# Windowed attention in six layers: the subtraction of the row maximum moves from VectorE to two TensorE matmuls into PSUM

**Trace summary.** How to read it: one execution, slowest core, us unless ns; L and a number is a source line. 1 busy time by engine, 2 the same in 40 slices (tenths; PEclk the granted TensorE clock), 3 DMA queues, 4 the chain that set the end, 5 groups by cost and what they waited for, 6 DMA issues and landing times.

```text
span 3775.6 us, 118356 instructions
## 1 busy us (share of the span) xinstructions
PE 3438.1 (91%) x46324; PEld 2804.6 (74%) x46324; DVE 3247.9 (86%) x4952; ACT 2026.9 (54%) x3948; POOL 2271.1 (60%) x1505
## 2 busy tenths in 40 slices
PE   4776999998899998899998899998999998999998
PEld 3555777777777777777777777777777777777776
DVE  4787999995999995999995999995999985999985
ACT  2333566653566653566653566653566653566653
POOL 2333766663766663766663766663766663766662
PEclk9787999999999999999998999999999999999998
DMA  1001000001000001000001000000000001000000
GB/s 42 8 6 33 1 0 0 0 0 30 1 0 0 0 0 30 1 0 0 0 0 30 1 0 0 0 0 30 1 0 0 0 0 30 1 0 0 0 0 23
DMA packets 41695, 25.21 MB, mean 7 GB/s; under 512 B 18316, under 2 KB 40080, under 8 KB 40848
## 3 DMA queue, kind: packets, MB, share of 16 engines
q1 hardware_dynamic: 41616, 23.99, 2.2%
HBM read 21.88 MB, written 2.10 MB: 6 GB/s over the span
## 4 chain that ended last, share of the span: by engine, by line
PE 51%; DVE 20%; issue 15%; ACT 11%; DVEq 1%; POOL 1%; SPq 0%; DMA 0%; ACTq 0%; POOLq 0%
PE banks L561 41%; DVE t L1026 6%; DVE banks L1017 5%; ACT sq L469 5%; PE banks L693 5%; PE banks L682 3%; ACT prob L473 3%; DVE ssq L1037 1%; ACT sq L465 1%; PE banks L615 1%; DVE x_l L933 1%; DVE x_nm L920 1%; DVE t L1011 1%; DVE xf L1043 1%; PE banks L806 1%
## 5 line engine op out<-in xcount | busy, mean ns | idle before, releaser
L359 POOL TENSOR_TENSOR rinv<-rinv,neghalf 128x16 f32<-128x16 f32 x384 | 1123.9, 2927 | 32.1
L465 ACT ACTIVATE sq<-banks 128x512 f32<-128x512 f32 x384 | 230.3, 600 | 973.1 <-PE banks L561 973.1
L369 POOL TENSOR_TENSOR qk<-t,rinv 128x1024 f32<-128x1024 f32 x384 | 732.1, 1907 | 31.9 <-DVE t L1026 2.2
L561 PE MATMUL banks<-wqkv_hi,xs_hi 128*128 128x512 f32 (+1 forms) x1536 | 598.4, 390 | 65.1 <-DVE t L1026 40.0
L357 POOL TENSOR_SCALAR rinv<-ssq 128x16 f32<-128x16 f32 x384 | 96.3, 251 | 794.2 <-DVE ssq L1037 794.2
L1011 DVE TENSOR_TENSOR t<-banks,tab 128x1024 f32<-128x1024 f32 x384 | 470.2, 1224 | 92.4 <-ACT sq L469 68.1
L561 PE MATMUL banks<-wqkv_hi,xs_lo 128*128 128x512 f32 (+1 forms) x1536 | 526.0, 342 | 0.0
L561 PE MATMUL banks<-wqkv_lo,xs_hi 128*128 128x512 f32 (+1 forms) x1536 | 525.8, 342 | 0.0
L1037 DVE TENSOR_REDUCE ssq<-sq 128x16 f32<-128x1024 f32 x384 | 464.2, 1209 | 19.2 <-ACT sq L469 19.2
L1026 DVE TENSOR_TENSOR t<-banks,t 128x1024 f32<-128x1024 f32 x384 | 470.5, 1225 | 1.0
L1017 DVE TENSOR_TENSOR banks<-banks,tab 128x1024 f32<-128x1024 f32 x384 | 469.9, 1224 | 0.6
(11 more groups left out here) (124 smaller groups left out, 6496.7 us busy)
## 6 DMA issues: line engine op xcount, KB each, us to landing
wcur<-in_L_ffn_Wqkv_dram SPq DMA_DIRECT2D x6, 1536.0 KB, 6.4
wcur<-in_L_ffn_Wo_dram SPq DMA_DIRECT2D x6, 512.0 KB, 7.3
xr<-in_x_dram SPq DMA_DIRECT2D x4, 512.0 KB, 6.5
ctxs<-in_ctx_dram SPq DMA_DIRECT2D x32, 64.0 KB, 1.7
out_dram<-xr SPq DMA_DIRECT2D x8, 256.0 KB, 2.4
wcur<-in_L_ffn_W_dram SPq DMA_DIRECT2D x6, 341.0 KB
wcur<-in_L_ffn_W_dram SPq DMA_DIRECT2D x6, 128.0 KB
wcur<-in_L_ffn_b_dram SPq DMA_DIRECT2D x30, 0.5 KB
```

The lines of the kernel that those rows point to most:

```text
L359: pool.tensor_tensor(rinv[:, k, :, :], rinv[:, k, :, :], neghalf[:, :].rearrange("p (a b) -> p a b", a=2), ALU.pow).then_inc(S("a_rinv"), 1)
L369: pool.tensor_tensor(qk[:, k, :, :, :], t1[:, k, :, :, :], rinv[:, k, :, :].unsqueeze(3).to_broadcast([P, 2, HH, DH]), ALU.mult).then_inc( ...
L465: act.activation(sq[:, k, 0, :, :], src[:, 0, :].rearrange("p (h d) -> p h d", d=DH), ACT.Square).then_inc(S("a_sq_q"), 1)
L561: return pe.matmul(dst, a, b, start=start, stop=stop, skip_group_check=True)
```

**Starting point.**

- time, median of 3 runs: 3775.24 us
- profiled execution, its time / its span: 3777.93 us / 3775.6 us
- granted TensorE clock, mean share of full: 0.962
- PE (matmul) busy: 3438.1 us, 91%
- DVE (VectorE) busy: 3247.9 us, 86%
- POOL (GpSimd) busy: 2271.1 us, 60%
- ACT (ScalarE) busy: 2026.9 us, 54%
- chain that ended last: PE 51%, DVE 20%, issue 15%, ACT 11%

**Reference program.**

```python
def local_attention(q, k, v):                     # q, k: l2-normed, scaled, rotated
    ...
    sim = jnp.einsum('bhwie,bhwje->bhwij', bq, bk2) * QK_SCALE
    sim = jnp.where(mask, -jnp.finfo(sim.dtype).max, sim)
    attn = jax.nn.softmax(sim, -1)
    out = jnp.einsum('bhwij,bhwje->bhwie', attn, bv2)
    return out.reshape(b, h, n, d)
...
for i in range(DEPTH):                            # DEPTH = 6
    x = attn_layer(shift_tokens(x), Wqkv[i], q_scale[i], k_scale[i], Wo[i]) + x
    x = ffn_layer(shift_tokens(x), ln_g[i], ln_b[i], W1[i], b1[i], W2[i], b2[i]) + x
```

**Modification.** After the scores, TensorE adds the negated row maximum to them in PSUM: per unit two matmuls of a new fp32r identity with `negmax` (now fp32r) broadcast along the keys. They are put into the projection, between q's three matmuls and k's three. VectorE no longer subtracts, and takes the row maximum of unit n+1 after the reciprocal and ahead of the multiplication that makes `o`. ScalarE's exponential reads the scores from PSUM.

```diff
-        negmax = sb("negmax", [P, 2, PAIRS])
+        negmax = sb("negmax", [P, 2, PAIRS], fp32r)
+        identr = sb("identr", [P, P], fp32r)
...
+            act.activation(identr[:, :], ident[:, :], ACT.Copy).then_inc(S("identb_ready"), 1)
...
             def exps(n):
                 act.wait_ge(S("a_sub"), n)
-                act.activation(prob[:, :, :, :], prob[:, :, :, :], ACT.Exp).then_inc(S("a_exp"), 1)
+                act.activation(prob[:, :, :, :].rearrange("p r h k -> p h r k"),
+                               SB_[:, :, 0:PAIRS * SEQ].rearrange("p h (r k) -> p h r k", k=SEQ), ACT.Exp).then_inc(S("a_exp"), 1)
...
-            def project(l, t, par, half, dst):
+            def project(l, t, par, half, dst, between=None):
...
                 for n, done in enumerate(("a_q", "a_k")):
+                    if n == 1 and between is not None:
+                        between()
                     mm(dst[:, n, :], xs_hi[:, par, 0:P], part(wqkv_hi, n), stop=False)
...
-                                   start=False, stop=r == PAIRS - 1)
+                                   start=False, stop=False)
                 m.then_inc(S("a_s"), 1)
+
+            def subtract_max(n):
+
+                pe.wait_ge(S("a_max"), n)
+                for h in range(2):
+                    m = mm(SB_[:, h, 0:PAIRS * SEQ], identr[:, :],
+                           negmax[:, h, :].unsqueeze(2).to_broadcast([P, PAIRS, SEQ]), start=False)
+                m.then_inc(S("a_sub"), 1)
...
                     pe.wait_ge(S("a_sum"), n + 3)
-                    project(l, 2 * i + k // 2 + 2, k // 2 % 2, k % 2, QB)
+                    project(l, 2 * i + k // 2 + 2, k // 2 % 2, k % 2, QB, lambda: subtract_max(n + 1))
+                elif within(i, k, 1):
+                    subtract_max(n + 1)
...
                 scores(l * UNITS + 1, l * OUTS)
+                subtract_max(l * UNITS + 1)
...
-            def less_max(n):
-                dve.wait_ge(S("a_max"), n)
-
-                dve.wait_ge(S("a_ptr"), n - 1)
-                dve.tensor_tensor(prob[:, :, :, :].rearrange("p r h k -> p h r k"), SC,
-                                  negmax[:, :, :].unsqueeze(3).to_broadcast([P, 2, PAIRS, SEQ]), ALU.add).then_inc(S("a_sub"), 1)
-
...
                 dve.reciprocal(rl[:, :, :, :], OUT[:, :, :, DH:DH + 1]).then_inc(S("a_rl"), 1)
+                if within(i, k, 1):
+                    row_max(n + 1)
                 dve.wait_ge(S("a_rl"), n)
                 dve.tensor_tensor(o[:, :, :, :].rearrange("p r h d -> p h r d"), OUT[:, :, :, 0:DH],
                                   rl[:, :, :, :].to_broadcast([P, 2, PAIRS, DH]), ALU.mult).then_inc(S("a_o"), 1)
-                if within(i, k, 1):
-                    row_max(n + 1)
-                    less_max(n + 1)
...
                 row_max(one)
-                less_max(one)
```

More of the change, by code:

```diff
@@ L567, in _ @@
             pe.wait_ge(S("wxT"), 1)
-            pe.wait_ge(S("identb_ready"), 1)
+            pe.wait_ge(S("identb_ready"), 2)
             def x_transpose(t, i, k):
```

**Predicted.** The prediction took a serial loop through the one projection buffer to bound the attention steps. It added 360 x 0.28 = 101 us for projecting steps and 4 us for layer starts, predicting 3880 us, range 3835 to 3915 us.

**After the run.** Change in run time: +3.2%.

The changed kernel takes 3895.5 us, the median of its runs, against 3773.81 us for the kernel before beside it: the ratio is 1.0316, with a 95% interval of 1.03 to 1.0333, and the medians differ by 121.7 us. One of its four runs took 6410.01 us, a slow execution, and the ratio leaves it out. The profiled execution took 3896.26 us, with a span of 3894.4 us and a mean granted clock of 0.961 (0.962 before).

The account below looks back on a forecast made before the run.

Parts of the forecast that it names:

- a loop through the projection buffer sets the step: Attention steps: a serial loop through the one projection buffer bounds them; its six matmuls take 1.68 us.
- VectorE's gain becomes idle time: VectorE ahead of a product waiting for ScalarE's square: the removed 0.691 us subtraction runs beside the loop and gains nothing.
- The rival, that VectorE sets the step: Attention steps: about half of VectorE's 0.69 us comes off each of 378 steps, about 3645 us; chance of faster 0.1.
- two matmuls in the projection cost 0.23 us a step: Between q and k: two matmuls of 256 columns, following each other by 0.11 us, add about 0.23 us of projection.
- the wait for the maximum: Before the new matmuls: row maximum ends about 0.1 us after q's matmuls in every second step; 0.28 us a step with matmuls.
- the starts of the layers cost 4 us in all: Starts of the 6 layers: 4 us more, on top of 101 us for the projecting steps.

**Why the prediction was right, and where its terms were off.**

The change made the kernel slower, 3773.81 to 3895.5 us, because it put two TensorE matmuls and a wait for the row maximum between the matmuls of q and of k. There they delay a serial loop that was already the limit: projection, ScalarE's square of k, VectorE's products and their sum, and only then the next projection into the same buffer. With the two matmuls moved behind k's, and everything else of the change kept, the kernel took 3777.58 us. In every second step the longest chain goes from the projection along TensorE's own transposes and scores to the next projection instead; both ways hold the projection, and no run shows which of the two alone would set the step.

- That a loop through the projection buffer sets the step, and that VectorE's gain becomes idle time: right. With the subtraction left out on every engine the kernel took 3759.52 us, 13.9 us less, where VectorE had some 265 us less to do; its idle time ahead of the first product grew from 13.9 to 50.6 us in a stretch of 500 us in which 38.0 us of subtraction had gone. The forecast put no gain at all there. What there was came mostly after a layer's last projection, where that loop no longer runs: the stretch from the last unit's product to the next layer's first fell from 107.57 to 105.08 us in the first layer. The rival, that VectorE sets the step, would have given some 130 us or more. VectorE was busy 434.2 of 500 us in the kernel before, from 600 to 1100 us, all the same. The Trainium skill, "Perfetto Trace Analysis", section "Identifying the Most-Contended Engine", takes the occupancy of VectorE as the measure for naming the engine to optimize first; here 265 us of VectorE's work that lay beside the loop brought 13.9 us. What less work in the products and the sum, which lie in the loop, would bring was not tried.
- That two matmuls in the projection cost 0.23 us a step, 83 us in all: right. Two matmuls of the same shape, put there into the kernel before without any wait, cost 79.7 us. The new matmuls themselves, moved from behind k's to between k's second and third, where they wait for nothing, cost 83.6 us (3777.58 to 3861.17). The Trainium skill, "TensorE: Matmul & The Clock Gate", section "Back-to-back issue gap", lists 262 cycles at 2.4 GHz for 256 columns as the gap of a single matmul, by which two would cost an estimated 0.22 us; the trace agrees, with 0.22 us from the first of the pair to the next matmul at a granted clock of 1.0.
- That the wait for the maximum adds about 0.05 us a step on the mean: too small. It was named for the right steps, every second one, in which VectorE splits x first, but at about 0.1 us in each. With the matmuls between k's second and third, where the maximum is long there, the kernel took 3861.17 us: the wait is worth 34.3 us, 0.19 us in each of 180 steps. What was mis-sized is not the lateness but the restart behind the wait. In each of these 180 steps of the changed kernel's trace the maximum ended 0.23 to 0.26 us after q's last matmul had begun, and matmuls of 512 columns followed each other after 0.23 us, so it was at most 0.03 us late. But the weight load of the new matmuls, which otherwise runs ahead of them, could not start before the wait was over, and the gap from q's last matmul to k's first was 0.64 us instead of 0.46.
- That the starts of the layers cost 4 us in all: too small. In the first layer the start grew by 1.38 us (25.75 to 27.13), or 8 us in six layers. Of it 1.02 us lie where a projection has to wait for the row maximum behind VectorE's sum and then for the two matmuls, which take 0.59 us there at a granted clock of 0.50; the rest is one more projecting step. The ends of the layers, to which the forecast gave nothing, grew by 1.06 us in the first layer and by 0.83 us on the mean of five; they scatter by as much from layer to layer, and no run shows what makes them grow.
- The sum was 105 us, and 121.7 us were measured. Three places of the same two matmuls split it: behind k's the whole change cost 4.2 us, between k's second and third matmul 83.6 us more, and between q's and k's, with the wait, 34.3 us more. In the 4.2 us two small things nearly cancel: in the first layer of that kernel the start was 1.00 us longer than before (26.75 against 25.75) and the projecting steps 1.31 us shorter (431.31 against 432.62).

**What to carry to other kernels.**

Before work is moved from a busy engine to another, find the serial loop that sets the step, and see on which side of it the old and the new place lie: an engine can be busy most of the time and still give almost nothing when work beside that loop is taken off it (13.9 us for 265 us of work here). If the receiving engine has a wait elsewhere in the same step, put the new work there; behind the last matmul that the loop waits for, this same work cost 4 us instead of 122. When a new wait is put into an engine's queue, look at what its producer does first in every variant of the step, since a wait that is missed by a little holds up the weight loads behind it too.

**What the runs showed of the hardware that was not expected.**

The record of ScalarE's exponential of 128x512 elements became shorter when it read PSUM in place of SBUF. The group in the kernel before, 600 to 1100 us:

```profile
L473 ACT ACTIVATE prob<-prob 128x512 f32<-128x512 f32 x55 | 34.5, 628 | 12.4 <-DVE prob L1056 12.3
```

And in the changed kernel:

```profile
L475 ACT ACTIVATE prob<-banks 128x512 f32<-128x512 f32 x52 | 30.9, 594 | 11.8 <-PE banks L564 11.8
```

The mean fell from 628 to 594 ns, although the output is now written in a permuted order. It is 593 or 594 ns in all four kernels whose exponential reads PSUM, and 623 and 628 ns in the two others. Whether ScalarE gained these 34 ns is not shown: its unchanged copies out of PSUM became 20 to 26 ns longer each in the changed kernel (that of the transposed probabilities from 604 to 626 ns). The Trainium skill, "VectorE: DVE Perf Modes", section "The TRN2 errata — SBUF-src ops pay a fixed extra latency per instruction", gives ScalarE 52 cycles at 1.2 GHz less from PSUM, an estimated 43 ns; the trace has 34 ns, in the same direction.

A 128x128 fp32r weight load takes 192 ns on the mean, longer than the time between two matmuls of 256 columns, and yet pairs of load and matmul follow each other at the matmuls' rhythm as long as nothing waits: in the kernel before such matmuls began at 804.04, 804.15, 804.27 and 804.39 us, each with a load of its own of 0.19 us. Where the load had to wait for the row maximum, the pair of new matmuls and the next one came 0.18 us later (0.64 in place of 0.46 us).
